# Two places in TensorE's order for the denominators and values of a graph, in place of six

## The chip, the cores and the metric

One Trainium2 chip, one of its cores. The metric is the device time of one execution in microseconds (us), and the time of a kernel is the median of its runs. A core has five engines with a queue of instructions each: TensorE (PE in the profile, with its weight loads as PEld), VectorE (DVE), ScalarE (ACT), GpSimd (POOL) and SyncE (SP), which here issues every DMA. The engines run side by side and wait for one another only where the kernel writes a semaphore wait.

## The reference

32 graphs of 256 nodes with 256 features go through two attention layers; `x` is (32, 256, 256) and `adj` (32, 256, 256), of zeros and ones.

```python
# layer 0
fp = x @ W_fc + b_fc
logits = (fp @ w_q + b_q) + (fp @ w_k + b_k).T + (1 - adj) * -1e9
x1 = softmax(leaky_relu(logits, 0.01)) @ fp + x
# layer 1: 8 heads of 32
Q, K, V = x1 @ W_q + b_q, x1 @ W_k + b_k, x1 @ W_v + b_v
scores = Q_h @ K_h.T / sqrt(32) + a[:, None] + c[None, :] + b_g + log(adj + 1e-9)
out = concat_h(softmax(scores) @ V_h) + x1        # a = x1 @ w_g[:256], c = x1 @ w_g[256:]
```

## The kernel before

The features stay transposed, and everything of one graph fits into single instructions of 128 partitions by 512 elements. The kernel is a software pipeline over graphs, written out by hand. Each engine has a function `step(k)`, run for k = 0 to 38, that names its operations in order; an operation of layer 0 takes graph k-1 or k-2, and those of layer 1 take k-3 to k-6. So one step holds work of up to six graphs, each engine walks its own list strictly in order, and waits on semaphores hold the lists together. A step costs one graph.

What the names in the lists stand for:

- TensorE, layer 0: `project0` (features times W_fc, into the PSUM tensor F), `key_row`, `transpose_p0` (the weights' transpose, four matmuls into X), `combine0` (weights times projected features, into X). Products that need accuracy are split into high and low parts, six matmuls for each half (`split_product`, L764).
- TensorE, layer 1: `keys`, `queries`, `node_values` (twelve matmuls each, in halves t or g of six, into F), `c_row` and `shift_row` (small transposes into X), `scores(k, h)` (L861: two matmuls of head h into the one bank S, needed only for the largest score of each row) and `scores_t(k, h)` (L893: two matmuls of head h, transposed, into T0 or T1 by turns).
- The denominators and values: `denominators(k, g, j)` (L904) and `weigh_values(k, g, j)` (L917) take head group g (four heads) and half j of the nodes. A call has four matmuls in the source, one for each head, and each stands on 32 columns of the array, the r-th at column 32 r. The trace shows two matmuls for each, eight for a call. A call is called a round here; a graph has eight rounds, four into D and four into O. The two halves j accumulate into the same output. Rounds that stand next to each other in TensorE's order form a place.
- VectorE: `largest(k, h)` (L686, reads S and so frees it), `weigh(k, h)` (L694, odd heads, out of T), `add_q` (L640: two numbers per partition, both inputs in SBUF), `q_low`, `k_low`, `divide`, `copy_ac`, `add_x`, `mask` and others.
- ScalarE: `exp(k, h)` (L532, out of T), `exp0`, `leak`, and copies out of PSUM.
- GpSimd: `weigh(k, h)` for the even heads (L383), `shift` (four small operations after the last `largest`, L368 to L377), `x_low`, `x1_low`, `normalize`, `penalize`, `add_bfc`, `add_eps`, `add_bv`, `add_x1`.
- SyncE: `load_x`, `load_adj`, `load_adjT`, `store`; `stack(k, r)` (L231) copies quadrant r of the queries and keys into the tensors `stacks` that both score products read, with three DMAs; `stack_c` (L242) and `stack_shift` (L252) put in two and sixteen rows.

Waits that the order of the work hangs on: `scores(h)` waits for the stack of quadrant h, for `stack_c` at h = 0, and for the `largest` before it, as S is one bank. `scores_t(0)` waits for `stack_shift`, and `scores_t(h)` for the bank T that head h-2 used: its `exp` for even heads, its `weigh` for odd ones. The last round's group waits for the `weigh` of its four heads. `stack_c` waits for all eight `scores_t` of two graphs before, as the stacks have two buffers. `shift_row` waits for GpSimd's `shift`.

Of the kernel before, what the change touches and what calls it, by code (L numbers as in the profile page):

```python
# [29 lines left out]
def build(nc, xT, adj, adjT, W_fc, b_fc, w_q, b_q, w_k, b_k, W_q, b_q1, W_k, b_k1, W_v, b_v, w_g, b_g, outT):  # L30
    ctx = ExitStack()
    with ctx:
# [128 lines left out]
        def has(k):  # L161
            return 0 <= k < BATCH
# [4 lines left out]
        def _(sp):  # L167
# [114 lines left out]
            for half in stored:  # L282
                sp.wait_ge(half, 16 * BATCH // 2)
# [2 lines left out]
        def _(pool):  # L286
# [103 lines left out]
            def step(k):  # L390
                if k == 0:
                    prepare()
                if has(k - 6):
                    weigh(k - 6, 6)
                if has(k - 1):
                    x_low(k - 1)
                if has(k - 2):
                    normalize(k - 2)
                if has(k - 1):
                    add_bfc(k - 1)  # L400
                if has(k - 5):
                    add_eps(k - 5)
                    weigh(k - 5, 0)
                if has(k - 6):
                    add_x1(k - 6)
                if has(k - 4):
                    add_bv(k - 4)
                if has(k - 3):
                    split_c(k - 3)
                if has(k - 5):  # L410
                    weigh(k - 5, 2)
                if has(k - 1):
                    penalize(k - 1)
                if has(k - 2):
                    x1_low(k - 2)
                if has(k - 5):
                    weigh(k - 5, 4)
                if has(k - 4):
                    shift(k - 4)
            over_graphs(step)  # L420

        @block.scalar
        def _(act):
# [121 lines left out]
            def step(k):  # L545
                if k == 0:
                    prepare0()
                if k == 2:
                    prepare1()
                if has(k - 2):  # L550
                    shift_0(k - 2)
                if has(k - 5):
                    copy_shift(k - 5)
                if has(k - 2):
                    exp0(k - 2)
                if has(k - 3):
                    q_high(k - 3)
                    k_high(k - 3)
                if has(k - 6):
                    log_d(k - 6)  # L560
                    reciprocal_d(k - 6)
                if has(k):
                    x_high(k)
                if has(k - 5):
                    exp(k - 5, 0)
                    exp(k - 5, 1)
                if has(k - 2):
                    p0T_high(k - 2)
                if has(k - 5):
                    exp(k - 5, 2)  # L570
                if has(k - 3):
                    copy_v(k - 3)
                if has(k - 5):
                    exp(k - 5, 3)
                    exp(k - 5, 4)
                    exp(k - 5, 5)
                if has(k - 2):
                    x1_high(k - 2)
                if has(k - 1):
                    fp_high(k - 1)  # L580
                if has(k - 3):
                    copy_c(k - 3)
                if has(k - 5):
                    exp(k - 5, 6)
                    exp(k - 5, 7)
                if has(k - 1):
                    leak(k - 1)
# [3 lines left out]
        def _(dve):  # L591
# [111 lines left out]
            def step(k):  # L703
                if k == 0:
                    prepare0()
                if k == 2:
                    prepare1()
                if has(k - 6):
                    weigh(k - 6, 7)
                if has(k - 2):  # L710
                    add_q(k - 2)
                    reciprocal0(k - 2)
                if has(k - 4):
                    largest(k - 4, 0)
                if has(k - 3):
                    q_low(k - 3)
                if has(k - 4):
                    largest(k - 4, 1)
# [4 lines left out]
                if has(k - 4):  # L723
                    largest(k - 4, 2)
                if has(k - 5):
                    weigh(k - 5, 1)
                if has(k - 2):
                    p0T_low(k - 2)
# [12 lines left out]
                if has(k - 5):  # L741
                    weigh(k - 5, 5)
                if has(k - 4):
                    largest(k - 4, 6)
                if has(k - 1):
                    make_qk(k - 1)
                    fp_low(k - 1)
                if has(k - 4):
                    largest(k - 4, 7)
                if has(k - 1):  # L750
                    mask(k - 1)
            over_graphs(step)

        @block.tensor
        def _(pe):
# [166 lines left out]
            def step(k):  # L922
                if k == 0:
                    prepare()
                if has(k - 3):
                    keys(k - 3, 1)
                if has(k - 5):
                    shift_row(k - 5)
                if has(k - 3):
                    queries(k - 3, 0)  # L930
                    queries(k - 3, 1)
# [10 lines left out]
                if has(k - 2):  # L942
# [12 lines left out]
                if has(k - 3):  # L955
                    node_values(k - 3, 1)
                if has(k - 4):
                    scores(k - 4, 3)
                if has(k - 5):
                    scores_t(k - 5, 3)  # L960
                    scores_t(k - 5, 4)
                if has(k - 2):
                    combine0(k - 2, 0)
                if has(k - 4):
                    scores(k - 4, 4)
                if has(k - 2):
# [15 lines left out]
                if has(k - 5):  # L982
# [3 lines left out]
                if has(k - 4):  # L986
                    scores(k - 4, 7)
                if has(k - 1):
                    key_row(k - 1)
                if has(k - 5):  # L990
                    weigh_values(k - 5, 0, 0)
                if has(k - 2):
                    keys(k - 2, 0)
            over_graphs(step)


# [29 lines left out]
```

## Time and profile before

| | us |
|---|---|
| median of 3 runs | 624.89 (624.32 to 626.57) |
| the profiled execution | 625.36 |
| its span, from the first to the last instruction | 623.57 |
| TensorE busy in the span | 579.4 |
| granted TensorE clock over the span, 1 being 2.4 GHz | 0.979 |

The profile is of one execution. An engine's busy time is the union of its instructions' intervals; matmuls overlap one another in it, so a TensorE that is always busy can still lose time between the starts of its instructions. The start times are therefore read here, not the durations alone.

### The profile page before, as it was taken

Reading aid. Unit: us, or ns where it says so; the run is one execution under the profiler, and the core shown is the slowest. Engines: PE = TensorE matmul, PEld = TensorE weight load, DVE = VectorE, ACT = ScalarE, POOL = GpSimd, SP = SyncE. Lnnn points to the kernel's source line nnn. Section 1 sums busy time; section 2 is a strip of 40 time slices with the busy share of each in tenths; the row PEclk is TensorE's granted clock in tenths of the full one; section 3 lists DMA queues with packets and bytes.
Section 4 is the critical chain, followed back from the end, with each engine's and each line's share of the span. In section 5 each row is a group of like instructions: output and inputs, shape, how many; then the busy total and the mean of one; then the engine's idle time right before and its main releaser. Section 6 shows DMA issues by size and latency. Waiting matters only on the chain.

```text
span 623.6 us, 15734 instructions
## 1 busy us (share of the span) xinstructions
PE 579.4 (93%) x5312; PEld 446.9 (72%) x5312; DVE 451.9 (72%) x912; ACT 391.2 (63%) x904; POOL 457.2 (73%) x683
## 2 busy tenths in 40 slices
PE   1377999999999999999999999999999999999785
PEld 1267778777788778777778778877778778876432
DVE  1246778877788878787787878787787878786522
ACT  2354776676666677676666677676666677665423
POOL 8143787777888787777887778777787778766534
PEclk9999999999999999999999999999999999999856
DMA  6126555556655655556665655556665555545511
GB/s 171 40 57 174 147 137 149 149 151 173 172 151 142 163 136 146 152 144 172 173 161 139 161 133 146 155 145 166 172 169 137 156 146 137 139 113 135 130 36 34
DMA packets 70335, 87.42 MB, mean 140 GB/s; under 512 B 10480, under 2 KB 45680, under 8 KB 70256
## 3 DMA queue, kind: packets, MB, share of 16 engines
q1 hardware_dynamic: 70256, 86.42, 53.8%
q8 instruction: 43, 0.70, 0.5%
q14 instruction: 36, 0.29, 0.2%
HBM read 26.62 MB, written 8.39 MB: 56 GB/s over the span
## 4 chain that ended last, share of the span: by engine, by line
PE 88%; POOL 3%; issue 3%; DVE 2%; ACT 2%; SPq 1%; DMA 0%; POOLq 0%; DVEq 0%; ACTq 0%
PE F L764 30%; PE S L861 12%; PE T L893 11%; PE D L904 11%; PE O L917 10%; PE X L764 7%; PE X L798 3%; PE X L873 1%; POOL stacks L295 1%; PE X L788 1%; PE X L848 1%; POOL pT L383 1%; DVE top L686 1%; SPq L231 1%; DMA stacks<-parts 0%
## 5 line engine op out<-in xcount | busy, mean ns | idle before, releaser
L686 DVE TENSOR_REDUCE top<-S 128x2 f32<-128x512 f32 x256 | 176.7, 690 | 60.9 <-PE S L861 56.9
L383 POOL TENSOR_TENSOR pT<-pT,wT 128x512 f32<-128x512 f32 x128 | 164.1, 1283 | 59.4 <-ACT pT L532 59.2
L532 ACT ACTIVATE T<-T 128x512 f32<-128x512 f32 x128 | 75.2, 587 | 68.3 <-PE T L893 68.3
L861 PE MATMUL S<-stacks 98*128 98x256 f32 x512 | 111.7, 300 | 6.1 <-DVE top L686 3.9
L893 PE MATMUL T<-stacks 100*128 100x256 f32 x512 | 103.0, 304 | 3.5 <-DVE pT L694 2.9
L861 PEld LDWEIGHTS S<-stacks 98*128 98x128 f32 x512 | 78.8, 191 | 35.8 <-issue 29.6
L893 PEld LDWEIGHTS T<-stacks 100*128 100x128 f32 x512 | 74.3, 192 | 33.0 <-issue 25.1
L694 DVE TENSOR_TENSOR pT<-T,wT 128x512 f32<-128x512 f32 x128 | 88.0, 688 | 9.2 <-ACT T L532 6.0
L532 ACT ACTIVATE pT<-T 128x512 f32<-128x512 f32 x128 | 76.0, 594 | 24.9 <-PE T L893 24.6
L917 PE MATMUL O<-pT,V 128*32 128x256 f32 x1024 | 82.6, 400 | 0.0
L904 PE MATMUL D<-pT,ones 128*32 128x256 f32 x1024 | 79.5, 407 | 0.7 <-POOL pT L383 0.6
L458 ACT ACTIVATE leaky<-masked,qk 128x256 f32<-128x256 f32 x64 | 29.1, 502 | 58.5 <-DVE top L632 58.5
L335 POOL TENSOR_SCALAR p0n<-p,rec 128x256 f32<-128x256 f32 x64 | 30.0, 479 | 30.8 <-DVE rec L644 30.8
L340 POOL TENSOR_TENSOR x_lo<-x1T,x_hi 128x512 fp32r<-128x512 f32 x32 | 41.0, 1281 | 10.8 <-ACT x_hi L488 8.6
L764 PE MATMUL F<-w_hi,x_hi 128*128 128x258 f32 x128 | 37.4, 292 | 12.1 <-POOL x_lo L304 12.1
L388 POOL TENSOR_TENSOR y_out<-y_out,x1b 128x512 f32<-128x512 f32 x32 | 41.3, 1291 | 5.6 <-DVE y_out L701 5.6
L644 DVE RECIPROCAL rec<-sum 128x2 f32<-128x2 f32 x32 | 5.3, 166 | 50.4 <-ACT p L472 50.4
L304 POOL TENSOR_TENSOR x_lo<-x_in,x_hi 128x512 fp32r<-128x512 f32 x32 | 41.1, 1286 | 0.8 <-ACT x_hi L447 0.7
L917 PEld LDWEIGHTS O<-pT,V 128*32 128x32 f32 x1024 | 25.0, 112 | 22.6 <-issue 12.3
L764 PE MATMUL F<-x_hi,wk_hi 128*128 128x256 f32 x128 | 39.2, 306 | 0.4 <-DVE fp_lo L623 0.3
L904 PEld LDWEIGHTS D<-pT,ones 128*32 128x32 f32 x1024 | 24.3, 112 | 21.1 <-issue 2.7
L764 PE MATMUL F<-x_hi,wq_hi 128*128 128x256 f32 x128 | 38.3, 299 | 0.0
(98 smaller groups left out, 1529.5 us busy)
## 6 DMA issues: line engine op xcount, KB each, us to landing
stacks<-parts SPq DMA_DIRECT2D x384, 128.0 KB, 2.4
x_in<-in_x SPq DMA_DIRECT2D x32, 256.0 KB, 2.9
adj_nat<-in_adj SPq DMA_DIRECT2D x32, 256.0 KB, 2.9
adj_tr<-in_adj_T SPq DMA_DIRECT2D x32, 256.0 KB, 3.0
out<-y_out SPq DMA_DIRECT2D x32, 256.0 KB, 2.2
stacks<-c_rows SPq DMA_DIRECT2D x32, 16.0 KB
stacks<-shift_rows SPq DMA_DIRECT2D x32, 16.0 KB
w<-in_L_gnn_W_fc SPq DMA_DIRECT2D x1, 256.0 KB, 2.8
```

Source lines behind the costliest of these rows:

```text
L304: nc.gpsimd.tensor_tensor(x_lo[k % 2][:, :, :], x_in[k % 2][:, :, :], x_hi[k % 2][:, :, :].bitcast(F32), ALU.subtract).then_inc(xlo_sb, 1)
L340: nc.gpsimd.tensor_tensor(x1_lo[k % 2][:, :, :], x1T[k % 2][:, :, :], x1_hi[k % 2][:, :, :].bitcast(F32), ALU.subtract).then_inc(x1lo_sb, 1)
L383: nc.gpsimd.tensor_tensor(pT[:, h, :, :], pT[:, h, :, :], wT[k % 2][:, :, :], ALU.mult).then_inc(pooled_sb, 1)
L388: nc.gpsimd.tensor_tensor(y_out[k % 2][:, :, :], y_out[k % 2][:, :, :], x1b[k % 2][:, :, :], ALU.add).then_inc(yout_sb, 1)
L532: nc.scalar.activation(dst, halves(T[h % 2][:, :]), ACT.Exp).then_inc(e_sb, 1)
L686: nc.vector.tensor_reduce(top1[k % 2][:, :, column:column + 1], halves(S[:, :]), AX.X, ALU.max).then_inc(top1_sb, 1)
L694: nc.vector.tensor_tensor(pT[:, h, :, :], halves(T[h % 2][:, :]), wT[k % 2][:, :, :], ALU.mult).then_inc(vectored_sb, 1)
L764: op = pe.matmul(dst, l[:, c, t0], r[:, c, t1], start=(n == 0), stop=(n == len(terms) - 1))
L861: op = pe.matmul(halves(S[:, :])[:, t, :], stacks[k % 2][0:SHIFT_ROW, 0, r, g, P * t:P * t + P], stacks[k % 2][0:SHIFT_ROW, 1, r, g, :], s ...
L893: op = pe.matmul(halves(T[h % 2][:, :])[:, j, :], stacks[k % 2][0:ROWS, 1, r, g, P * j:P * j + P], stacks[k % 2][0:ROWS, 0, r, g, :], star ...
L904: op = pe.matmul(halves(D[:, :])[HD * r:HD * r + HD, g, :], ones[:, :], pT[:, 4 * g + r, j, :], start=(j == 0), stop=(j == NT - 1), tile_p ...
L917: op = pe.matmul(halves(O[:, :])[HD * r:HD * r + HD, g, :], V[k % 3][:, j, HD * h:HD * h + HD], pT[:, h, j, :], start=(j == 0), stop=(j == ...
```

## The change

TensorE's list puts the eight rounds in two places. `denominators(k-6, 0, 1)` joins the next step's rounds of group 1, and all six of them follow `scores(k-4, 0)` without anything between; `weigh_values(k-5, 0, 0)` and `denominators(k-5, 0, 0)` stand together between `c_row` and `scores(k-4, 6)`. The other operations of the list shift around them: `keys` ends the step before, `scores_t` 0 to 7 and `scores` 1 to 7 interleave anew with the products. The lists of the other engines are put in an order to go with it: VectorE's `add_q` goes ahead of `weigh(k-6, 7)`, GpSimd's `weigh(6)` comes a step earlier, ahead of `shift`, with `x_low` last, and SyncE sends stack 1 after `stack_c` and the loads of the adjacency after the stacks. No operation is added, removed or altered, and no wait.

```diff
@@ TensorE, step(k) @@
                 if has(k - 3):
-                    keys(k - 3, 1)
-                if has(k - 5):
-                    shift_row(k - 5)
-                if has(k - 3):
                     queries(k - 3, 0)
                     queries(k - 3, 1)
+                if has(k - 5):
+                    shift_row(k - 5)
                 if has(k - 4):
                     scores(k - 4, 0)
                 if has(k - 6):
+                    denominators(k - 6, 0, 1)
                     denominators(k - 6, 1, 0)
                     denominators(k - 6, 1, 1)
                     weigh_values(k - 6, 0, 1)
+                    weigh_values(k - 6, 1, 0)
+                    weigh_values(k - 6, 1, 1)
+                if has(k - 2):
+                    transpose_p0(k - 2)
                 if has(k - 4):
                     scores(k - 4, 1)
-                if has(k - 6):
-                    weigh_values(k - 6, 1, 0)
-                if has(k - 2):
-                    transpose_p0(k - 2)
-                if has(k - 6):
-                    weigh_values(k - 6, 1, 1)
+                if has(k - 3):
+                    node_values(k - 3, 0)
                 if has(k - 5):
                     scores_t(k - 5, 0)
                     scores_t(k - 5, 1)
                 if has(k - 4):
                     scores(k - 4, 2)
                 if has(k - 3):
-                    node_values(k - 3, 0)
+                    node_values(k - 3, 1)
+                if has(k - 2):
+                    combine0(k - 2, 0)
                 if has(k - 5):
                     scores_t(k - 5, 2)
-                if has(k - 3):
-                    node_values(k - 3, 1)
                 if has(k - 4):
                     scores(k - 4, 3)
                 if has(k - 5):
                     scores_t(k - 5, 3)
+                if has(k - 2):
+                    combine0(k - 2, 1)
+                if has(k - 5):
                     scores_t(k - 5, 4)
-                if has(k - 2):
-                    combine0(k - 2, 0)
                 if has(k - 4):
                     scores(k - 4, 4)
-                if has(k - 2):
-                    combine0(k - 2, 1)
                 if has(k - 1):
                     project0(k - 1, 0)
                 if has(k - 5):
                     scores_t(k - 5, 5)
+                    scores_t(k - 5, 6)
                 if has(k - 4):
                     scores(k - 4, 5)
...
                 if has(k - 5):
-                    scores_t(k - 5, 6)
+                    weigh_values(k - 5, 0, 0)
+                    denominators(k - 5, 0, 0)
                 if has(k - 4):
                     scores(k - 4, 6)
-                if has(k - 5):
-                    denominators(k - 5, 0, 0)
-                    scores_t(k - 5, 7)
-                    denominators(k - 5, 0, 1)
-                if has(k - 4):
-                    scores(k - 4, 7)
                 if has(k - 1):
                     key_row(k - 1)
                 if has(k - 5):
-                    weigh_values(k - 5, 0, 0)
+                    scores_t(k - 5, 7)
                 if has(k - 2):
                     keys(k - 2, 0)
+                if has(k - 4):
+                    scores(k - 4, 7)
+                if has(k - 2):
+                    keys(k - 2, 1)
@@ VectorE, step(k) @@
+                if has(k - 2):
+                    add_q(k - 2)
                 if has(k - 6):
                     weigh(k - 6, 7)
                 if has(k - 2):
-                    add_q(k - 2)
                     reciprocal0(k - 2)
...
@@ GpSimd, step(k) @@
-                if has(k - 6):
-                    weigh(k - 6, 6)
-                if has(k - 1):
-                    x_low(k - 1)
                 if has(k - 2):
                     normalize(k - 2)
                 if has(k - 1):
+                    penalize(k - 1)
                     add_bfc(k - 1)
...
                 if has(k - 5):
-                    weigh(k - 5, 4)
+                    weigh(k - 5, 6)
                 if has(k - 4):
                     shift(k - 4)
+                if has(k):
+                    x_low(k)
@@ SyncE, step(k) @@
                 if has(k):
                     load_x(k)
-                if has(k - 5):
-                    load_adjT(k - 5)
                 if has(k - 4):
                     stack_c(k - 4)
+                    stack(k - 4, 1)
                     stack(k - 4, 2)
-                if has(k - 1):
-                    load_adj(k - 1)
                 if has(k - 5):
                     stack_shift(k - 5)
                 if has(k - 4):
                     stack(k - 4, 3)
+                if has(k):
+                    load_adj(k)
+                if has(k - 4):
+                    load_adjT(k - 4)
+                if has(k - 3):
+                    stack(k - 3, 0)
                 if has(k - 6):
                     store(k - 6)
-                if has(k - 3):
-                    stack(k - 3, 0)
-                    stack(k - 3, 1)
```

ScalarE's list changes too: `exp0` comes right after `shift_0`, `copy_shift` between `q_high` and `k_high`, `p0T_high` ahead of `exp(0)`, `copy_v` ahead of `exp(2)`, and `x_high` between `exp(3)` and `exp(4)`.

## Rows read from the trace of the kernel before

**Rows 1.** The first page: busy us, share of the span, instructions.

```profile
PE 579.4 (93%) x5312; PEld 446.9 (72%) x5312; DVE 451.9 (72%) x912; ACT 391.2 (63%) x904; POOL 457.2 (73%) x683
```

**Rows 2.** Busy time by stretch; then clock, DMA share, GB/s.

```profile
80.05:551.98 471.93, 471.71 (x4484) 369.24 (x4483) 379.28 (x756) 323.48 (x756) 377.47 (x567) 1.00 0.59 153
...
583.23:623.57 40.34, 30.04 (x218) 14.78 (x218) 12.82 (x19) 13.21 (x24) 17.31 (x20) 0.67 0.16 44
```

**Rows 3.** TensorE in order of time: first score pairs of graphs 2, 29.

```profile
80.05 0.40 PE L861 MATMUL S<-stacks 98*128 98x256 f32 x2
...
551.98 0.40 PE L861 MATMUL S<-stacks 98*128 98x256 f32 x2
```

**Rows 4.** All waits of TensorE from 80 to 552 us.

```profile
PE S L861 <- issue: 0.2, 1, 0.2
```

**Rows 5.** TensorE in order of time; start us, first start to last end.

```profile
307.06 0.40 PE L861 MATMUL S<-stacks 98*128 98x256 f32 x2
307.38 1.07 PE L904 MATMUL D<-pT,ones 128*32 128x256 f32 x16
308.27 0.61 PE L917 MATMUL O<-pT,V 128*32 128x256 f32 x8
308.82 0.50 PE L861 MATMUL S<-stacks 98*128 98x256 f32 x2
309.25 0.64 PE L917 MATMUL O<-pT,V 128*32 128x256 f32 x8
309.82 0.65 PE L798 MATMUL X<-ident,p0n 128*128 128x128 f32 x4
310.41 0.64 PE L917 MATMUL O<-pT,V 128*32 128x256 f32 x8
...
316.56 0.40 PE L893 MATMUL T<-stacks 100*128 100x256 f32 x2
316.80 0.40 PE L861 MATMUL S<-stacks 98*128 98x256 f32 x2
```

**Rows 6.** `add_q` over the run (ns min/median/max), VectorE and GpSimd around one.

```profile
L640 DVE TENSOR_TENSOR top0q<-top,qk x32: 152/1235/1247, 22.6 to 550.0; 128x2 f32<-128x2 f32 x32
...
303.21 0.69 DVE L686 TENSOR_REDUCE top<-S 128x2 f32<-128x512 f32 x1 [0.65 <-PE S L861]
...
305.11 1.24 DVE L640 TENSOR_TENSOR top0q<-top,qk 128x2 f32<-128x2 f32 x1
...
304.87 0.22 POOL L377 TENSOR_TENSOR shift_parts<-shift,shift_parts 128x16 fp32r<-128x16 f32 x1
305.05 1.28 POOL L383 TENSOR_TENSOR pT<-pT,wT 128x512 f32<-128x512 f32 x1
```

**Rows 7.** Groups of instructions from 100 to 500 us; busy us, mean ns.

```profile
L694 DVE TENSOR_TENSOR pT<-T,wT 128x512 f32<-128x512 f32 x92 | 63.3, 688 | 2.6 <-ACT T L532 0.2
...
L904 PEld LDWEIGHTS D<-pT,ones 128*32 128x32 f32 x724 | 16.5, 108 | 13.0
...
L532 ACT ACTIVATE pT<-T 128x512 f32<-128x512 f32 x92 | 54.6, 594 | 15.3 <-PE T L893 15.3
```

**Rows 8.** SyncE's issues, TensorE after them, in order of time; landing.

```profile
63.51 0.66 SPq L252 DMA_DIRECT2D stacks<-shift_rows  x1
...
66.29 0.60 PE L893 MATMUL T<-stacks 100*128 100x256 f32 x3
...
315.34 3.81 SPq L231 DMA_DIRECT2D stacks<-parts  x6
...
332.79 5.06 SPq L231 DMA_DIRECT2D stacks<-parts  x6
...
339.12 0.67 SPq L242 DMA_DIRECT2D stacks<-c_rows  x1
...
342.12 0.47 PE L861 MATMUL S<-stacks 98*128 98x256 f32 x2
...
DMA to landing us min/median/max: 2.3/2.4/4.1
```

More of the change, by code:

```diff
@@ L402, in step @@
                     add_eps(k - 5)
-                    weigh(k - 5, 0)
                 if has(k - 6):
@@ L407, in step @@
                     add_bv(k - 4)
+                if has(k - 5):
+                    weigh(k - 5, 0)
+                    weigh(k - 5, 2)
                 if has(k - 3):
@@ L410, in step @@
                 if has(k - 5):
-                    weigh(k - 5, 2)
-                if has(k - 1):
-                    penalize(k - 1)
+                    weigh(k - 5, 4)
                 if has(k - 2):
@@ L551, in step @@
                     shift_0(k - 2)
-                if has(k - 5):
-                    copy_shift(k - 5)
-                if has(k - 2):
                     exp0(k - 2)
@@ L557, in step @@
                     q_high(k - 3)
+                if has(k - 5):
+                    copy_shift(k - 5)
+                if has(k - 3):
                     k_high(k - 3)
@@ L561, in step @@
                     reciprocal_d(k - 6)
+                if has(k - 2):
+                    p0T_high(k - 2)
+                if has(k - 5):
+                    exp(k - 5, 0)
+                    exp(k - 5, 1)
+                if has(k - 3):
+                    copy_v(k - 3)
+                if has(k - 5):
+                    exp(k - 5, 2)
+                    exp(k - 5, 3)
                 if has(k):
@@ L564, in step @@
                 if has(k - 5):
-                    exp(k - 5, 0)
-                    exp(k - 5, 1)
-                if has(k - 2):
-                    p0T_high(k - 2)
-                if has(k - 5):
-                    exp(k - 5, 2)
-                if has(k - 3):
-                    copy_v(k - 3)
-                if has(k - 5):
-                    exp(k - 5, 3)
                     exp(k - 5, 4)
@@ L716, in step @@
                     q_low(k - 3)
-                if has(k - 4):
-                    largest(k - 4, 1)
-                if has(k - 3):
                     k_low(k - 3)
@@ L723, in step @@
                 if has(k - 4):
+                    largest(k - 4, 1)
+                if has(k - 2):
+                    p0T_low(k - 2)
+                if has(k - 4):
                     largest(k - 4, 2)
@@ L726, in step @@
                     weigh(k - 5, 1)
-                if has(k - 2):
-                    p0T_low(k - 2)
                 if has(k - 4):
@@ L742, in step @@
                     weigh(k - 5, 5)
-                if has(k - 4):
-                    largest(k - 4, 6)
                 if has(k - 1):
@@ L748, in step @@
                 if has(k - 4):
-                    largest(k - 4, 7)
+                    largest(k - 4, 6)
                 if has(k - 1):
                     mask(k - 1)
+                if has(k - 4):
+                    largest(k - 4, 7)
             over_graphs(step)
@@ L925, in step @@
                 if has(k - 3):
-                    keys(k - 3, 1)
+                    queries(k - 3, 0)
+                    queries(k - 3, 1)
                 if has(k - 5):
                     shift_row(k - 5)
-                if has(k - 3):
-                    queries(k - 3, 0)
-                    queries(k - 3, 1)
                 if has(k - 4):
@@ L937, in step @@
                     weigh_values(k - 6, 0, 1)
+                    weigh_values(k - 6, 1, 0)
+                    weigh_values(k - 6, 1, 1)
+                if has(k - 2):
+                    transpose_p0(k - 2)
                 if has(k - 4):
                     scores(k - 4, 1)
-                if has(k - 6):
-                    weigh_values(k - 6, 1, 0)
-                if has(k - 2):
-                    transpose_p0(k - 2)
-                if has(k - 6):
-                    weigh_values(k - 6, 1, 1)
+                if has(k - 3):
+                    node_values(k - 3, 0)
                 if has(k - 5):
@@ L951, in step @@
                 if has(k - 3):
-                    node_values(k - 3, 0)
+                    node_values(k - 3, 1)
+                if has(k - 2):
+                    combine0(k - 2, 0)
                 if has(k - 5):
                     scores_t(k - 5, 2)
-                if has(k - 3):
-                    node_values(k - 3, 1)
                 if has(k - 4):
@@ L960, in step @@
                     scores_t(k - 5, 3)
+                if has(k - 2):
+                    combine0(k - 2, 1)
+                if has(k - 5):
                     scores_t(k - 5, 4)
-                if has(k - 2):
-                    combine0(k - 2, 0)
                 if has(k - 4):
                     scores(k - 4, 4)
-                if has(k - 2):
-                    combine0(k - 2, 1)
                 if has(k - 1):
@@ L990, in step @@
                 if has(k - 5):
-                    weigh_values(k - 5, 0, 0)
+                    scores_t(k - 5, 7)
                 if has(k - 2):
                     keys(k - 2, 0)
+                if has(k - 4):
+                    scores(k - 4, 7)
+                if has(k - 2):
+                    keys(k - 2, 1)
             over_graphs(step)
```

2 lines of the change are left out of this document (removed).

## The prediction

> **What bounds the kernel now.** I read the page's first line, then the busy time by stretch, the waits of TensorE, and its instructions in order of time. TensorE is busy 93% of the span and the other three engines 63 to 73% [rows 1]. From 80.05 to 551.98 us it is busy 471.71 of 471.93 us at the full clock of 2.4 GHz, and the last 40 us are a different regime: 0.67 of the clock and an idle quarter [rows 2]. Graph 2's first score pair starts at 80.05 and graph 29's at 551.98 [rows 3], so 27 steps take 471.93 us, 17.48 us each. In that stretch TensorE's list of waits has one line, 0.2 us [rows 4]. So here one step costs what TensorE's own instructions cost, and the reader should price only those, then ask whether the data keep up with a shorter step.
>
> But "busy" hides what a switch costs. In [rows 5] a score pair between ordinary matmuls takes 0.24 us to the next start (316.56 to 316.80), 0.12 a matmul. A D or O round is eight matmuls on 32 columns each. One alone takes 0.57 (309.25 to 309.82). Three in a row take 308.82 - 307.38 = 1.44. So a further round costs (1.44 - 0.57) / 2 = 0.435, and there is 0.135 once per place. The pair before a place takes 0.32 or 0.33 in place of 0.24 (307.06 to 307.38): 0.08. The pair between two places takes 0.43 (308.82 to 309.25): 0.08 of it is entry, so 0.11 is exit. **A place costs 0.135 + 0.08 + 0.11 = 0.325 us beside its rounds.** Around transposes it is somewhat less: the four between two places, 309.82 to 310.41, take 0.59, and at a little under a matmul's 0.12 each that leaves some 0.14 for exit and entry, where the pair had 0.19.
>
> **The change, part by part.**
>
> TensorE: nothing is added or removed, eight rounds a graph stay (8 x 0.435 = 3.5 us), and places go from six to two. That is 4 x 0.325 = 1.30 us a step, on the engine that sets the end; one place touched transposes on its exit before and one does after, so that term cancels. The step becomes 17.45 - 1.30 = 16.15 us, where 17.45 is the distance of like issues in neighbouring steps (315.34 and 332.79 [rows 8]), and 17.48 has a few hiccups in it.
>
> Full steps: 27 x 1.30 = 35.1 us. The other five graphs' worth of places is 20, or 6.5 us at 0.325 (more at the tail's clock), in steps that are partly waiting: I take half, 3 us; the bounds are 0 and 8.
>
> Do the data keep up? I laid TensorE's new order out with the 0.12 a matmul, 0.11 a transpose (estimated from the four above), and the places as above, from the start of queries(k-3, 0): shift_row 1.41, scores 0 at 1.55, the six-round place 1.88 to 4.59, transposes, scores 1 at 5.08, scores_t 0 at 6.05, scores 2 at 6.52, scores_t 3 at 8.68, scores 4 at 9.86, scores_t 5 at 10.82, scores 5 at 11.29, the two-round place 12.57 to 13.55, scores 6, key_row, scores_t 7 at 14.11, scores 7 at 15.12, keys(k-2, 1) to 16.1. Against this:
>
> S bank. largest starts 0.43 us after its pair (a pair is 0.40 long, then 0.03) and takes 0.69 [rows 6], so the bank is back after 1.15 to 1.2 us. The closest pairs are now 1.43 apart. VectorE's list at that point is weigh 3, largest 4: exp 3 ends near 8.68 + 0.43 + 0.59 = 9.7, weigh 3 near 10.4, largest 4 at 11.05, for scores 5 at 11.29 [rows 6, 7]. Margin 0.2, cost nothing; without it the loss is what is late. The T banks: weigh 1 ends near 8.3 for scores_t 3 at 8.68, exp 4 at 10.75 for scores_t 6 at 11.06.
>
> Shift chain. From largest 7's start to the end of shift's last operation is 304.87 + 0.22 - 303.21 = 1.88 us [rows 6]. From scores 7 that is 2.31, and shift_row stands 0.24 + 0.71 + 1.41 = 2.36 behind scores 7 (the pair, a half of keys, both halves of queries). Margin zero: I charge 0 to 0.05 a step. GpSimd's weigh 6 now stands ahead of shift, but x1_low ends near 13.7 and weigh 6, 1.28 us, near 15.2, and shift cannot start before 16.3. Behind shift now stands x_low, 1.3 us, then normalize, which ends near 3.5 for transposes at 4.6. Over the 27 steps GpSimd is busy 377.47 / 27 = 14.0 us a step and VectorE 379.28 / 27 = 14.0 [rows 2], against 16.1: neither is the bound.
>
> add_q. It takes 1.235 us in the median and 0.152 at least for 2 x 128 elements, and ends with the GpSimd multiply that runs over it (305.05 + 1.28 = 306.33, as add_q's 305.11 + 1.24) [rows 6]. Moved ahead of weigh 7, it falls where GpSimd still waits for largest 7. If it stays at 1.24, exp0, rec0 and normalize end 1.1 later, at about 3.8, the shift rows copy some 0.4 to 1 later, and T0 waits about 0.1 a step, 3 us in all; I take it as freed. The Trainium skill, "SBUF — State Buffer", section "Who interferes with whom", says that a VectorE instruction with two SBUF inputs takes a shared read port with GpSimd, and that whichever starts first holds it for its whole length. The trace agrees in the two durations; by that rule the sum is the one with add_q freed, and without it 3 us more.
>
> SP's queue. stack_c waits for the last scores_t pair of the step before. From its end at 14.51, c rows go out (0.67), then two stacks, whose six issues take 3.81 [rows 8] and 0.04 between the stacks, then the shift rows at 14.51 + 0.7 + 3.9 = 19.1, that is 3.05 of the next step. The page has no landing time for the 16 KB transfers. Below: the 2.3 us minimum of a stack. Above: the rows where TensorE started already, 342.12 - 339.12 = 3.00 for c and 66.29 - 63.51 = 2.78 for shift [rows 8]; a stack's longest is 4.1. So c lands by 17.5 for scores 0 at 17.70 and shift at 5.35 to 5.83 for scores_t 0 at 6.05: margins 0.2 and 0.2 to 0.7. But such a six once took 5.06 [rows 8]; of the 22 between 100 and 500 us nine took 0.2 to 1.3 longer. With a margin of 0.2 to 0.5 that makes 0.18 to 0.10 us of wait a step. The load of adj and adjT moves behind the stacks, with 5 us and more until use; stack 1 moves out of the busy six, and has from 17 to 21.
>
> I charge 0.13 a step for the waits: 27 x 0.13 = 3.5 us.
>
> **Sum.** 35.1 + 3 - 3.5 = 34.6 us. The profiled execution took 625.36 us, 1.79 beyond its span of 623.57; after: 590.8. The median of the runs, 624.89, is 0.47 lower, so 590.3.
>
> **The rivals.**
>
> (a) The rows arrive late as a rule. If scores_t 0 waits 0.4 to 0.7 us for the shift rows each step (landing 3.0 to 3.3, or long issues in most steps), the cost is 27 x (0.55 - 0.13) = 11 us: about 602; at a landing of 4.1 the wait is 1.1, 27 x 0.97 more, 616. For it: all the spare time on that way is gone. Against: it must exceed the 2.78 and 3.00 seen.
>
> (b) Four score pairs stand 1.43 apart where they stood wider; a VectorE that is 0.25 late at each gives back 1.0 a step: 617. For it: margins of 0.2. Against: VectorE keeps 2 us of idle time a step, and add_q's 1.1 with it.
>
> (c) A longer row of rounds may not hold its 0.435. The longest in the trace at full clock is three rounds (24 matmuls). If weight loads came onto the path from the fourth on, two loads of 0.11 [rows 7] a round, three rounds, cost 0.65 a step: 27 x 0.65 = 18, about 608. Against: rounds two and three hide theirs. The Trainium skill, "TensorE: Matmul & The Clock Gate", section "Part 3: Packing small matmuls — row/col tiling", says that a weight load overlaps matmuls in flight only when its row group differs; all rounds use all rows, so by that rule every load should show. The trace does not agree: three rounds hide theirs. By the rule the time would be that of (c).
>
> (d) Slower: the SP queue becomes the bound. Scores_t 0 follows the step's last scores_t by 7.65 us; the seven issues and the landing need 4.6 + 2.5 = 7.1. It decides from 7.65 + 1.30 = 8.95 on: every six issues as long as 5.06 (+1.26) and landings of 4.1 give 4.6 + 1.26 + 4.1 = 9.96, 2.3 of wait a step, about 649. Against: that is the worst of each, every time.
>
> **How the numbers follow.** The forecast, 590.3, has 0.72, and alone it spans 585 to 594 (the ramp's bounds, waits of 0.05 to 0.25). (a) 0.14, (b) 0.06, (c) 0.03, (d) 0.03, and 0.02 that a mix of (a) and (b) eats it all. From 583 to 603 holds the forecast and the nearer part of (a). Half a per cent, 3.1 us, is about what runs of this kernel can tell from no change; faster 0.95, within 0.02, slower 0.03.
>
> **What would show it.** Like instructions in neighbouring steps 16.1 to 16.3 us apart; 48 D and O matmuls in a row taking 0.135 + 6 x 0.435 = 2.75 us; add_q at 0.15; TensorE still busy over 98% in the middle; a few tenths of wait at the first T pair for the shift rows, in some steps. Wrong if the T or S pairs show waits for VectorE or ScalarE in every step, if six rounds take over 3 us, or if the step exceeds 16.5.

## The result, and the profile of the changed kernel

The changed kernel takes 591.7 us in the median of its first runs (589.38 to 594.39) beside 625.65 of the kernel before, a ratio of 0.948 with a 95% interval of 0.9448 to 0.9512. In a second set of runs it takes 590.6 (588.11 to 591.79) beside 623.67, 0.9464 (0.944 to 0.9488). The forecast was 590.3, within 583 to 603. Slow runs are in no ratio below: the profiled one of scalar_list_old, 725.63 us at a mean clock of 0.753, and three of the six of adj_ahead, 653.64 to 654.77.

The first page of the changed kernel, and its busy time by stretch, cut at the same two score pairs as before (graph 2's first and graph 29's first):

```profile
PE 537.0 (91%) x5312; PEld 450.7 (77%) x5312; DVE 427.0 (73%) x912; ACT 406.4 (69%) x904; POOL 460.6 (78%) x683
```

```profile
77.29:518.84 441.55, 438.29 (x4486) 374.35 (x4483) 355.44 (x756) 337.74 (x756) 380.75 (x567) 1.00 0.64 163
...
550.19:587.58 37.39, 24.82 (x228) 13.93 (x226) 12.67 (x19) 13.28 (x24) 16.72 (x19) 0.86 0.21 55
```

The 27 full steps take 441.55 us where they took 471.93 [rows 2]: 30.4 of the 36.0 us that the span lost. The stretch ahead of them is 80.05 - 77.29 = 2.8 us shorter and the one behind 71.6 - 68.7 = 2.9 (from 551.98 and 518.84 to the ends). The second of these is the least sure, as its clock differs from one execution to the next: over the last stretch it is 0.86 here and was 0.67 before [rows 2]. The profiled execution of the second set shows it:

```profile
77.31:517.86 440.55, 438.48 (x4485) 374.48 (x4483) 355.38 (x756) 337.79 (x756) 380.76 (x567) 1.00 0.64 163
...
550.20:589.99 39.79, 27.29 (x228) 14.61 (x228) 12.68 (x19) 13.28 (x24) 17.12 (x21) 0.76 0.20 55
```

There the stretch ahead is 2.7 us shorter than before, and the one behind, 589.99 - 517.86 = 72.1, is 0.5 longer.

In the first profile TensorE is now idle in the middle for 3.3 us, where it was for 0.2. All that idle time is in its list of waits for that stretch (waiter and releaser, us in total, times, longest):

```profile
PE T L892 <- DMA stacks<-shift_rows: 3.1, 4, 1.1
PE S L860 <- DMA stacks<-parts: 0.2, 1, 0.2
```

The order of one step, TensorE alone, with the six-round place, the two-round place, and the first score pair of the next step (the columns are start, then us from first start to last end):

```profile
307.04 0.49 PE L860 MATMUL S<-stacks 98*128 98x256 f32 x2
307.46 1.50 PE L903 MATMUL D<-pT,ones 128*32 128x256 f32 x24
308.78 1.48 PE L916 MATMUL O<-pT,V 128*32 128x256 f32 x24
310.19 0.65 PE L797 MATMUL X<-ident,p0n 128*128 128x128 f32 x4
...
317.87 0.38 PE L847 MATMUL X<-ident,c_parts 128*2 128x128 f32 x2
318.18 0.64 PE L916 MATMUL O<-pT,V 128*32 128x256 f32 x8
318.63 0.61 PE L903 MATMUL D<-pT,ones 128*32 128x256 f32 x8
319.18 0.50 PE L860 MATMUL S<-stacks 98*128 98x256 f32 x2
...
323.21 0.48 PE L860 MATMUL S<-stacks 98*128 98x256 f32 x2
```

Six rounds take 310.19 - 307.46 = 2.73 us, where [rows 5] had three in 1.44. The step from 307.04 to 323.21 is 16.17. Of the 27 distances between first score pairs 20 are within 0.1 us of 16.17, and seven are longer, up to 17.55; their mean is 441.55 / 27 = 16.35. The steps lose 441.55 - 27 x 16.17 = 5.0 us, the list of waits shows 3.3: a matmul ahead of a wait counts as busy to its end, so short delays don't appear in it. In six of the seven it is the first scores_t pair that comes late, by 0.2 to 1.4 us; in the seventh it is a score pair that waits for its stack, by 0.4. One of the six, on SyncE and on TensorE:

```profile
434.28 5.43 SPq L231 DMA_DIRECT2D stacks<-parts  x6
440.14 0.66 SPq L252 DMA_DIRECT2D stacks<-shift_rows  x1
...
442.45 0.74 PE L892 MATMUL T<-stacks 100*128 100x256 f32 x4 [1.12 <-DMA stacks<-shift_rows]
```

The six stack issues took 5.43 us in place of the 3.82 of a usual step (from 304.75), so the shift rows were issued at 440.14, and scores_t 0 began 2.31 us after that, having waited 1.12. VectorE's add_q is free of GpSimd in all 32 graphs:

```profile
L639 DVE TENSOR_TENSOR top0q<-top,qk x32: 149/151/284, 22.6 to 517.4; 128x2 f32<-128x2 f32 x32
```

### The profile page after: what moved, and what is told of

The parts are those of the page before. It is cut to its first block, busy times and chain, and to the rows that moved or that the text cites. A ratio compares the mean times of both kernels' runs of the same rounds, so it can differ in the third digit from the quotient of the medians.

```text
span 587.6 us, 15734 instructions
## 1 busy us (share of the span) xinstructions
PE 537.0 (91%) x5312; PEld 450.7 (77%) x5312; DVE 427.0 (73%) x912; ACT 406.4 (69%) x904; POOL 460.6 (78%) x683
## 4 chain that ended last, share of the span: by engine, by line
PE 78%; SPq 6%; POOL 4%; issue 4%; DVE 3%; DMA 3%; ACT 2%; POOLq 0%; DVEq 0%; ACTq 0%
PE F L763 27%; PE S L860 11%; PE T L892 10%; PE O L916 8%; PE D L903 8%; PE X L763 8%; SPq L231 5%; PE X L797 3%; DMA stacks<-shift_rows 2%; DVE top L685 1%; POOL stacks L295 1%; PE X L787 1%; PE X L847 1%; PE X L872 1%; POOL pT L383 1%
## 5 line engine op out<-in xcount | busy, mean ns | idle before, releaser
L860 PE MATMUL S<-stacks 98*128 98x256 f32 x512 | 113.1, 302 | 3.1 <-DVE top L685 2.8
L892 PE MATMUL T<-stacks 100*128 100x256 f32 x512 | 96.3, 290 | 8.2 <-DMA stacks<-shift_rows 4.0
L903 PE MATMUL D<-pT,ones 128*32 128x256 f32 x1024 | 71.0, 396 | 0.9 <-DVE pT L693 0.9
L916 PE MATMUL O<-pT,V 128*32 128x256 f32 x1024 | 68.9, 387 | 0.0
L916 PEld LDWEIGHTS O<-pT,V 128*32 128x32 f32 x1024 | 30.7, 111 | 24.3 <-POOL pT L383 6.0
L903 PEld LDWEIGHTS D<-pT,ones 128*32 128x32 f32 x1024 | 30.8, 112 | 23.6 <-issue 2.3
L700 DVE TENSOR_TENSOR y_out<-O,recD 128x512 f32<-128x512 f32 x32 | 22.1, 692 | 27.9 <-PE O L916 27.9
L763 PE MATMUL X<-pT_hi,fp_hi 128*128 128x256 f32 x128 | 36.5, 285 | 1.4 <-DVE pT_lo L647 1.4
L368 POOL TENSOR_TENSOR top1a<-top,ac 128x16 f32<-128x16 f32 x32 | 6.9, 217 | 39.3 <-DVE top L685 39.3
```

The source lines that it names most:

```text
L763: op = pe.matmul(dst, l[:, c, t0], r[:, c, t1], start=(n == 0), stop=(n == len(terms) - 1))
L860: op = pe.matmul(halves(S[:, :])[:, t, :], stacks[k % 2][0:SHIFT_ROW, 0, r, g, P * t:P * t + P], stacks[k % 2][0:SHIFT_ROW, 1, r, g, :], s ...
L892: op = pe.matmul(halves(T[h % 2][:, :])[:, j, :], stacks[k % 2][0:ROWS, 1, r, g, P * j:P * j + P], stacks[k % 2][0:ROWS, 0, r, g, :], star ...
L903: op = pe.matmul(halves(D[:, :])[HD * r:HD * r + HD, g, :], ones[:, :], pT[:, 4 * g + r, j, :], start=(j == 0), stop=(j == NT - 1), tile_p ...
L916: op = pe.matmul(halves(O[:, :])[HD * r:HD * r + HD, g, :], V[k % 3][:, j, HD * h:HD * h + HD], pT[:, h, j, :], start=(j == 0), stop=(j == ...
```

## The experiments

Each kernel ran beside the kernel before on the same chip; times are medians, and ratios are to that. The changed kernel is at 0.9464 to 0.948; the second figure is this run's:

> The changed kernel itself, beside the two below on one chip. Both theories: 590 to 594 us, ratio 0.948.

It gave 590.6.

**How much is a place?** Two kernels split a place of the changed kernel. The first:

```diff
                     denominators(k - 6, 1, 1)
+                if has(k - 2):
+                    transpose_p0(k - 2)
+                if has(k - 6):
                     weigh_values(k - 6, 0, 1)
                     weigh_values(k - 6, 1, 0)
                     weigh_values(k - 6, 1, 1)
-                if has(k - 2):
-                    transpose_p0(k - 2)
```

> The changed kernel with transpose_p0 moved between the third and the fourth of the six rounds: three places in place of two, the same work, every other list as it is. Theory (a place costs 0.3 us beside its rounds): 0.3 us more in each of 32 steps, 0.05 of it given back because scores_t 0 comes later and waits less for the shift rows: 8 to 10 us above the changed kernel, about 600. Rival (the gain came from the new order of the other engines, or from whatever else moved): no difference, 592.

It took 604.72 us, 0.9696 (0.9672 to 0.972): 14 above the changed kernel, not 8 to 10, with steps of 16.78, 0.61 more. TensorE and GpSimd at the split:

```profile
262.82 1.50 PE L903 MATMUL D<-pT,ones 128*32 128x256 f32 x24
264.43 0.66 PE L797 MATMUL X<-ident,p0n 128*128 128x128 f32 x4
265.02 1.50 PE L916 MATMUL O<-pT,V 128*32 128x256 f32 x24
...
262.17 1.28 POOL L304 TENSOR_TENSOR x_lo<-x_in,x_hi 128x512 fp32r<-128x512 f32 x1
263.43 0.94 POOL L335 TENSOR_SCALAR p0n<-p,rec 128x256 f32<-128x256 f32 x2
```

From the three D rounds to the transposes it is 1.61 us, where three rounds took 1.44 [rows 5]: the transposes start 0.06 us behind the end of normalize (263.43 + 0.94), which stands behind x_low. So a wait of some 0.17 us came on top of the place, and the cut was not clean; the list of waits shows none of it. The rest of the 0.61 beyond a place is in pairs further down that start a little late, and was not traced to a cause. The second split has data that are ready:

```diff
                     weigh_values(k - 5, 0, 0)
-                    denominators(k - 5, 0, 0)
                 if has(k - 4):
                     scores(k - 4, 6)
+                if has(k - 5):
+                    denominators(k - 5, 0, 0)
```

> The changed kernel with scores 6 between the two rounds of the second place: three places, nothing else moved. The data of scores 6 are ready by then (it stands 1.8 us behind scores 5). Theory (a place costs 0.325 us beside its rounds, and what split_place lost beyond that was the wait for normalize): step 16.49, 9 to 11 us above the changed kernel, 600 to 602. Rival (splitting a place costs 0.6 us a step, as split_place lost): 610.

598.02 us, 0.9573 (0.9537 to 0.961), with steps of 16.44 to 16.46 where none waits, 0.28 more than 16.17.

```profile
305.85 0.64 PE L916 MATMUL O<-pT,V 128*32 128x256 f32 x8
306.42 0.51 PE L860 MATMUL S<-stacks 98*128 98x256 f32 x2
306.85 0.64 PE L903 MATMUL D<-pT,ones 128*32 128x256 f32 x8
307.42 0.43 PE L787 MATMUL X<-ident,qk 128*128 128x128 f32 x2
```

A round alone takes 0.57 again (305.85 to 306.42), and scores 6 between two places 0.43. The rival's 0.6 a place is out. The time over the changed kernel is about 7 us (the ratios differ by 0.0109, of 624), less than the 9 to 11 expected: 27 steps at 0.28 make 7.6.

**The same from the other side.** One round of the kernel before is moved, then three:

```diff
                 if has(k - 6):
+                    denominators(k - 6, 0, 1)
                     denominators(k - 6, 1, 0)
...
                     scores_t(k - 5, 7)
-                    denominators(k - 5, 0, 1)
```

> The kernel before, with one round alone moved: denominators(0, 1) goes from the end of a step to the head of the next step's first place. Five places in place of six, all other lists as before. Theory: 0.325 us less in each full step and something in the others, 9 to 10 us: 615 to 617. Rival (a place costs nothing by itself): 625.

617.33 us, 0.989 (0.9857 to 0.9923). The shortest steps are 17.16, 0.29 less than 17.45; the median is 17.21, as many of them are some 0.07 longer. In all it is 6.8 us, where 9 to 10 were expected. For three places the two rounds weigh_values(k - 6, 1, 0) and (k - 6, 1, 1) follow weigh_values(k - 6, 0, 1) as well.

> The kernel before, with denominators(0, 1) and both halves of weigh_values(., 1, .) moved into the first place: six rounds there as in the changed kernel, and two places of one round. Three places, all other lists as before. Theory: three times 0.3 us a step, 27 to 30 us if nothing waits: 596 to 600; each 0.1 us of wait a step adds 3. Rival (a place costs nothing by itself, or six rounds in a row do not hold their pace): 615 or more.

617.19 us, 0.99 (0.9866 to 0.9933): the two places taken away beyond the first bring nothing, and the theory is missed by 17 us. The shortest steps are 17.22 to 17.23. TensorE behind the six rounds:

```profile
219.81 0.72 PE L893 MATMUL T<-stacks 100*128 100x256 f32 x4
220.49 0.47 PE L861 MATMUL S<-stacks 98*128 98x256 f32 x2
220.80 0.29 PE L764 MATMUL F<-wv_hi,x_hi 128*128 128x258 f32 x1
...
222.47 0.46 PE L861 MATMUL S<-stacks 98*128 98x256 f32 x2
222.97 0.74 PE L893 MATMUL T<-stacks 100*128 100x256 f32 x4
223.57 0.39 PE L764 MATMUL X<-pT_hi,fp_hi 128*128 128x256 f32 x1
...
224.39 0.29 PE L861 MATMUL S<-stacks 98*128 98x256 f32 x1
```

The six rounds keep their pace (2.72 us, from 216.38 to 219.10, as in the changed kernel), and five_places has shown that a place costs something, so neither of the rival's reasons holds, though the time is in its range. But the four matmuls of scores_t 0 and 1 take 0.68 us to the next start (219.81 to 220.49) where four take 0.48, the score pair of 220.49 takes 0.31, that of 222.47 takes 0.50 in place of 0.24, scores_t 3 and 4 take 0.60, and the first six of combine0 0.82 in place of 0.71. That is 0.20 + 0.07 + 0.26 + 0.12 + 0.11 = 0.76 us of small delays, which the list of waits shows only in part, against the 0.65 that two more places should give. The ordinary step of the changed kernel, with the other lists in their new order, has none of them. That they are waits for data is the likely reading, but for most of them the trace names no releaser: here what places give, such delays take.

**Are the other lists the gain, or a condition of it?** TensorE's list and the other four were exchanged as wholes.

> The new lists of VectorE, ScalarE, GpSimd and SyncE with TensorE's list of before: six places. Theory (places set the step): 17.45 us a step as before or a little more, 622 to 632. Rival (the other lists bring the gain, through add_q freed from GpSimd above all): 592 to 605.

> TensorE's new list with the lists of before on the other four engines. Theory (a place's cost sets the step, the other lists only keep the data in time): most of the gain stays, but GpSimd's weigh 6 stands behind shift again and ends some 0.4 us after the round that needs it, and add_q is held up again: 0.3 to 0.8 us of waits a step, 600 to 615. Rival (the other lists bring the gain): 620 or more.

The theories missed by 76 and 103 microseconds: 707.56 us, 1.1344 (1.1315 to 1.1373), with steps of 20.15, and 718.31 us, 1.151 (1.1478 to 1.1542), with steps of 20.6. The rival, that the other lists bring the gain, is out by the first of the two; that the second lies above its 620 says nothing for it. TensorE's waits from 120 to 500 us, of the first and then of the second:

```profile
PE S L860 <- DVE top L685: 15.9, 19, 0.8
PE T L892 <- ACT pT L531: 13.3, 19, 0.7
PE X L872 <- POOL shift_parts L377: 9.3, 19, 0.5
```

```profile
PE X L764 <- DVE pT_lo L648: 25.2, 18, 1.4
PE X L788 <- DVE qk L618: 16.2, 19, 0.9
PE X L798 <- POOL p0n L335: 6.4, 17, 0.4
```

In the first, score pairs wait 0.8 us for largest, scores_t for exp 0.7, and shift_row for GpSimd's shift 0.5 (19 steps each). In the second, combine0 waits 1.4 for the low half of p0T, key_row 0.9 for qk and the transposes 0.4 for normalize. Neither half of the change is faster than before; the gain needs both. Two lists, each put back alone into the changed kernel, first ScalarE's, then SyncE's (VectorE's and GpSimd's were not tried alone):

> The changed kernel with ScalarE's list of before. Theory (the mixed kernels are slow because an engine's list names an operation behind one that comes late in TensorE's order): the copy p0T_high stands behind exp 1, whose scores_t TensorE now starts 1.2 us after the transposes, so combine0 waits 1.0 to 1.5 us a step for it, 625 to 640. Rival (it is another engine's list that makes the mixed kernel slow): 590 to 600.

It took 646.0 to 647.6 us, 1.0361 (1.033 to 1.0391). TensorE's only wait in the list from 120 to 500 us, and VectorE's for the same data, in the profiled execution:

```profile
PE X L763 <- DVE pT_lo L647: 18.3, 18, 1.0
...
DVE pT_lo L647 <- ACT pT_hi L479: 37.8, 18, 2.1
```

Combine0 waits 1.0 us in each step for VectorE's pT_lo, which waits for ScalarE's copy behind exp 1, where the theory put it. The time lies 6 to 8 us above the theory's range and far from the rival's. As the mean clock of the profiled execution was 0.753, the wait's length at the full clock stays open.

> The changed kernel with SyncE's list of before: four issues and the load of adj between c rows and shift rows, load_x and load_adjT ahead of the c rows, store ahead of stacks 0 and 1. Theory (the way to the shift rows has 0.6 us less of stacks than the changed kernel but 0.6 more for adj, and the c rows are issued 1 us later): both rows land close to their use, 588 to 600, between sync_order and the changed kernel or a little above. Rival (SyncE's list is what makes the mixed kernel slow): 620 or more.

612.23 us, 0.9794 (0.9761 to 0.9828), 12 above the theory's range and 8 below the rival's, with steps from 16.2 to 19.3. The longest:

```profile
178.90 1.98 SPq L220 DMA_DIRECT2D adj_tr<-in_adj_T  x1
180.99 0.67 SPq L242 DMA_DIRECT2D stacks<-c_rows  x1
...
183.58 0.56 PE L860 MATMUL S<-stacks 98*128 98x256 f32 x2 [1.76 <-issue]
184.07 2.79 PE L903 MATMUL D<-pT,ones 128*32 128x256 f32 x24
186.63 0.65 PE L916 MATMUL O<-pT,V 128*32 128x256 f32 x4
```

```profile
183.58:202.88 19.30, 18.04 (x167) 14.35 (x167) 13.17 (x28) 12.19 (x28) 13.71 (x21) 0.91 0.56 141
```

The load of adjT took 1.98 us to issue, so the c rows went out at 180.99, and scores 0 began 2.59 us later, at 183.58, having waited 1.76. Then three D rounds took 2.56 us (184.07 to 186.63) in place of 1.32 (307.46 to 308.78 above): the step's clock is 0.91. The wait cost its own length, and the lower clock behind it 1.2 us in these rounds alone. So the c rows were close to their use, as the theory had it, and long issues ahead of them cost far more than it allowed; for the shift rows no scores_t 0 waits in this run. The c rows are not all of it: TensorE's list of waits from 120 to 500 us has 5.9 us in 10 waits ahead of score pairs, and 4.6 in 7 of c_row for GpSimd's `split_c`.

**Is add_q's wait part of the step?** In the kernel before, add_q alone is moved ahead of weigh 7.

> The kernel before, with VectorE's add_q ahead of weigh 7, as in the changed kernel; nothing else. Theory (TensorE's instructions set the step, and add_q's wait for GpSimd is hidden): add_q falls from 1.24 to 0.15 us and the time stays, 622 to 626. Rival (add_q's wait is a part of the step): 1 us a step, 595 to 600.

624.02 us, 0.9997 (0.9978 to 1.0015). Add_q fell to this (ns, min/median/max):

```profile
L640 DVE TENSOR_TENSOR top0q<-top,qk x32: 154/170/287, 22.9 to 548.5; 128x2 f32<-128x2 f32 x32
```

An engine's op became 1.07 us shorter in every step and the step stayed 17.45. By the rule of the Trainium skill that the prediction named (the page "SBUF — State Buffer", "Who interferes with whom") the one that starts first holds the port, and this trace agrees: nothing but the order of two operations changed.

**What do the middle steps still lose?** SyncE's queue, first lengthened ahead of the shift rows:

```diff
+                if has(k):
+                    load_adj(k)
+                if has(k - 4):
+                    load_adjT(k - 4)
                 if has(k - 5):
                     stack_shift(k - 5)
                 if has(k - 4):
                     stack(k - 4, 3)
-                if has(k):
-                    load_adj(k)
-                if has(k - 4):
-                    load_adjT(k - 4)
```

> The changed kernel with both loads of the adjacency ahead of the shift rows on SyncE's queue, 1.17 us of issues more. In the profile of the changed kernel the shift rows land 0.7 us before scores_t 0 in a step without a long issue. Theory (the way over SyncE's queue is what scores_t 0 waits for): it waits 0.45 to 0.5 us in every step and more behind long issues, 12 to 18 us above the changed kernel, 602 to 609. Rival (the late rows come from crowded transfers, not from the queue): 590 to 594.

647.3 us in the mean of three runs (643.73 to 649.14), 1.0367 (1.0323 to 1.0411). The queue is the way, but the size is some four times what was expected: 57 us above the changed kernel's 590.6, and not 12 to 18.

```profile
263.38:284.86 21.48, 19.32 (x169) 16.79 (x167) 13.21 (x28) 12.70 (x29) 14.16 (x22) 0.84 0.50 125
284.86:303.59 18.73, 16.44 (x169) 13.92 (x167) 13.16 (x28) 12.51 (x29) 14.15 (x22) 1.00 0.56 144
303.59:321.07 17.48, 16.45 (x170) 13.93 (x167) 13.17 (x28) 12.51 (x29) 14.15 (x22) 1.00 0.59 152
```

```profile
PE T L892 <- DMA stacks<-shift_rows: 29.6, 21, 2.5
...
PE T L892 <- DMA stacks<-shift_rows: 2.2, 1, 2.2
```

The middle one of the 27 steps is 17.48, 1.3 more than 16.17, where 0.5 was expected: scores_t 0 waits 29.6 / 21 = 1.4 us. The expectation took the issues alone. The shift rows now lie behind 512 KB of loads as well: scores_t 0 starts some 2.8 us after their issue (2.5 to 3.3), where it started 2.3 after it when it waited in the changed kernel. The step from 263.38 to 284.86 waited 2.2 us at that place (the second line, of this step alone) and is 21.48 long, 4.0 above the middle one: its clock is 0.84. The step after it, 18.73 long, waited 2.3 there, at the full clock; so a long wait is followed by the lower clock sometimes, not always. Over steps of 16.17, 27 x 1.3 = 35 us is the ordinary lateness, and the longer steps, with a mean of all of 18.10, add another 17. The 27 steps are 47 us above the changed kernel's 441.55; the rest lies outside them.

Then shortened:

```diff
-                if has(k):
-                    load_x(k)
                 if has(k - 4):
                     stack_c(k - 4)
-                    stack(k - 4, 1)
                     stack(k - 4, 2)
+                if has(k):
+                    load_x(k)
                 if has(k - 5):
                     stack_shift(k - 5)
...
                     load_adjT(k - 4)
-                if has(k - 3):
-                    stack(k - 3, 0)
                 if has(k - 6):
                     store(k - 6)
+                if has(k - 3):
+                    stack(k - 3, 0)
+                    stack(k - 3, 1)
```

> The changed kernel with another order on SyncE alone: stack 1 goes back behind stack 0, in the step before, and load_x goes behind stack 2, so that the shift rows stand behind four issues after the c rows and not six, and store goes ahead of stack 0. Theory (what the middle steps lose beyond 16.17 us is scores_t 0 waiting for the shift rows behind long issues on SyncE's queue, 0.19 us a step): the waits go, step 16.17 to 16.2, 4 to 6 us below the changed kernel, about 587, and its runs lie closer together. Rival (the rows are late because the transfers crowd one another, or the slow issues come from something outside the queue's order and move elsewhere): no difference.

586.01 us (585.35 to 588.21), 0.9398 (0.9375 to 0.9422), the fastest kernel of the study, 4.6 us below the changed kernel on the same chip, with intervals that do not touch.

```profile
77.64:514.14 436.50, 436.50 (x4485) 373.91 (x4483) 355.49 (x756) 337.65 (x756) 380.38 (x567) 1.00 0.65 165
```

The 27 steps take 436.50 us, 16.17 each, TensorE busy in all of it, and the list of its waits is empty there. The run moved three things at once, load_x, stack 1 and the store; which of them counts most was not tried.

## Why the prediction was right

- **The bound.** Right: the step is TensorE's own instructions. Add_q_first changes another engine's work and not the time; sync_order has a TensorE that is busy in 436.50 of 436.50 us.
- **A place costs 0.325 us.** Right in kind, a little high: the ordinary step fell from 17.45 to 16.17, 1.28 for four places, 0.32 each. From start to next start, added up over one such step of each kernel, the eight rounds take 3.73 us in place of 4.28, 0.55 less against 4 x 0.135 = 0.54, and everything else 0.73 less against 4 x 0.19 = 0.76; so the 1.28 is where the prediction put it. A single place measured 0.28 (split_second) and 0.29 (five_places), so the size depends on the neighbours: the score pair ahead of the six rounds, for one, now stands behind shift_row and takes 0.42 (307.04 to 307.46), not 0.33. 27 x 1.28 = 34.6 us against 35.1.
- **Rounds keep 0.435 in a longer row.** Right: six in 2.73, forecast 2.75. Rival (c) is out. By the Trainium skill ("TensorE: Matmul & The Clock Gate", "Part 3: Packing small matmuls — row/col tiling") a weight load overlaps matmuls in flight only when its row group differs; six rounds on all rows hide their loads, so for this shape the page and the measurement differ, and the measurement decides.
- **The waits, 0.13 a step.** The place and the cause were right (the shift rows behind long issues, in six of the seven long steps), the size was a little low. The steps lose 16.35 - 16.17 = 0.18 each, 5.0 us. The prediction kept the 0.03 a step of small delays that the kernel before has (17.48 against 17.45), 0.8 us, and charged 3.5 on top, so its 3.5 stands against 5.0 - 0.8 = 4.2. Sync_order takes the delays away and wins about as much, 4.6.
- **The full steps.** 34.6 - 5.0 + 0.8 = 30.4 us, against 35.1 - 3.5 = 31.6 in the prediction; in the second profile it is 471.93 - 440.55 = 31.4.
- **Ramp, 3 us.** About right, as far as can be told. The medians differ by 625.65 - 591.7 = 34.0 us and in the second set by 33.1; less the full steps of the profile of each set, that leaves 3.6 and 1.7 outside them. The first profile alone gives 2.8 + 2.9 = 5.6, but its execution, 589.38, is the fastest of its four, with a clock of 0.86 at the end; the stretch ahead of the full steps is 2.7 to 2.8 us shorter in both. The half of 6.5 was a guess between bounds, and that it fits is in part luck. Add_q hardly comes into it: freed alone (add_q_first), it leaves the whole time at 0.9997, interval 0.9978 to 1.0015, so it gives 1.4 us at most in the order of before.
- **Add_q at 1.24 would cost 3 us.** Freed as foreseen, 0.151 in the median. The price if it were not was not tried.
- **Rivals.** (a) happens in six steps of 27 and not as a rule; (b) did not occur, no score pair waits for VectorE in the middle steps' list of waits, and sync_order's 27 steps, whose list of TensorE is the same, are all 16.17; (d) did not, but adj_ahead shows that it was nearer than the text made it: 1.17 us more of issues ahead of the shift rows, with their loads, gave 647, slower than before. What the pricing of (a) and (d) lacked is the lower clock, which follows some of the long waits.
- **What the prediction did not see** is how narrow the order is. It checked the new lists against each other and found margins of 0.2 us, and took them as given. With TensorE's list new and the other four old, or the reverse, a step is 20.6 or 20.15, and three_places shows that fewer places alone can bring nothing.

## What to carry to other kernels

Price a switch between kinds of tile by the starts on both sides of it, since "busy 100%" hides it, and multiply by the places, not by the work. In a software pipeline written as one list for each engine, a new order of one engine is a change of all: lay out the start times of the new order and check each waiter, the DMA queue's issues included. When the bound engine has no waits left, look at the spread of step lengths and not at the median; the few long ones show which queue to shorten next.

## What the runs showed of the hardware

- A D or O round of eight matmuls on 32 columns costs 0.43 us in a row and about 0.14 once per place, and a full-width pair beside it 0.08 us more on entry and 0.11 on exit ([rows 5]; one place more or less, with another order otherwise kept, is 0.28 to 0.29).
- SyncE's DMA issues of 0.6 us sometimes take 1 to 2.2 us (six in 5.43 where 3.82 is usual), in every kernel here; what makes them long stays open.
- TensorE's clock went to the lower of its two levels, 1.2 GHz, for a stretch at the end of single waits of 1.76 us (sync_list_old, mean 0.91 over that step) and 2.2 us (adj_ahead, 0.84), in the middle of otherwise dense work. It stayed at 2.4 GHz after the 1.12 of the changed kernel and after one wait of 2.3 (adj_ahead, the step after). In tensor_list_only combine0 waits 1.4 us in every step; from 107 to 485 us the clock is the higher one all the same, and behind the wait that ends at 485.24 it is 0.64 up to 490.00. So the length of the last wait alone does not tell when the clock falls; what does stays open. In the step of adj_ahead the wait cost its length and 21.48 - 16.17 - 2.2 = 3.1 us more.
